# Reordering the first two rounds, moving the first slots' weight copies, and splitting the last loads of an attention and expert kernel

## The edit

In round one, TensorE's order becomes: transposes, link 1, attention of step 3, logits, link 2, the two gate products of step zero, prefix, link 3, an up product, link 4, an up product. Before, it was attention, transposes, logits, prefix, the four links and then the four products. ScalarE and VectorE follow in their orders; both down centrings of rounds zero and one come behind the chain's copies on ScalarE. Step zero's products wait only for the banks that they write. In later rounds one product (in round two, two of them) goes ahead of the prefix. Four weight copies per engine for the first slots move from behind the rounds into round seven on VectorE, and into round seven and between the last activations on ScalarE; the first two row transposes move between the last products. The last loads of `token_results` are issued in halves, one half of each step from each of two queues, instead of even steps from one and odd steps from the other.

```diff
-            for s in range(0, STEPS, 2):
-                sp.dma_start(tiles(first_y, s), res_v[:, s * G:(s + 1) * G, :]).then_inc(y_in[s], 16)
+            for s in range(STEPS):
+                sp.dma_start(tiles(first_y, s)[:, 0:G // 2], res_v[:, s * G:s * G + G // 2, :]).then_inc(y_in[s], 16)
...
@@ scalar
-            centre_down(0, 1)
             for i in range(1, STEPS):
+                if i == 1:
+                    xT_copy(1)
+                    chain_copy(1, 1, T1)
+                    squares(3)
+                    tanh(1)
+                    chain_copy(1, 3, R_sb)
+                    chain_copy(1, 4, A_sb)
+                    centre_down(0, 1)
+                    centre_down(1, 2)
+                    continue
                 if i >= 2:
                     for a in range(MC):
                         silu(i - 2, a)
                 if i + 2 < STEPS:
                     squares(i + 2)
                 xT_copy(i)
+                if i == STEPS - 1:
+                    act.wait_ge(gu_in, 32)
+                    gate_experts(0)
+                    weight_copy_of(0)
                 tanh(i)
                 if i >= 3:
                     ysh_copy(i - 3)
-                if i == 1:
-                    chain_copy(1, 1, T1)
-                    chain_copy(1, 3, R_sb)
-                    chain_copy(1, 4, A_sb)
                 centre_down(i, i + 1)
-            for i in range(STEPS - 2, STEPS):
-                for a in range(MC):
-                    silu(i, a)
+            silu(STEPS - 2, 0)
+            weight_copy_of(1)
+            silu(STEPS - 2, 1)
+            weight_copy_of(2)
+            silu(STEPS - 1, 0)
+            row_copy(0)
+            weight_copy_of(3)
+            silu(STEPS - 1, 1)
+            row_copy(1)
...
-            act.wait_ge(gu_in, 32)
-            gate_experts(0)
-            for r in range(AHEAD):
-                weight_copy_of(r)
-            for r in range(BEHIND):
-                row_copy(r)
             ysh_copy(DIRECT - 1)
+            row_copy(2)
...
@@ vector
-                if i + 2 < STEPS:
+                if 1 < i < STEPS - 2:
                     variance2(i + 2)
                 if i == 1:
                     xnT_copy(6)
+                if i == STEPS - 1:
+                    dve.wait_ge(gu_in, 32)
+                    up_experts(0)
+                    for r in range(AHEAD):
+                        up_copy(r)
                 choose(i)
                 if i == 1:
+                    head_blocks(1)
+                    variance2(3)
                     xnT_copy(7)
                 else:
                     hidden(i - 2, 1)
                 places(i)
-                if i == 1:
-                    head_blocks(1)
...
-            dve.wait_ge(gu_in, 32)
-            up_experts(0)
-            for r in range(AHEAD):
-                up_copy(r)
...
@@ tensor
                 if i == 0 and a == 0 and part == 0:
                     pe.wait_ge(shared_in, 48)
-                    pe.wait_ge(xnT_done, STEPS)
+                if i == 0 and a == 0:
+                    pe.wait_ge(xnT_done, STEPS - 1 + part)
                 if i == 0 and a == 1:
-                    for b in range(B):
-                        pe.wait_ge(chain_sb[b], 5)
+                    pe.wait_ge(chain_sb[part], 5)
...
             for i in range(1, STEPS):
+                if i == 1:
+                    rows_T(1)
+                    link(1, 1, S_sb[1][:], Wf)
+                    attention(3)
+                    logits(1)
+                    link(1, 2, Wf, T1[1][:])
+                    shared(0, 0, 0)
+                    shared(0, 1, 0)
+                    prefix(1)
+                    link(1, 3, Gm[1][:], mixT[:])
+                    shared(0, 0, 1)
+                    link(1, 4, LT[:], R_sb[1][:])
+                    shared(0, 1, 1)
+                    continue
                 if i + 2 < STEPS:
                     attention(i + 2)
                 rows_T(i)
-                if i >= 2:
-                    shared(i - 1, 0, 0)
+                shared(i - 1, 0, 0)
                 logits(i)
                 if i >= 3:
                     shared_down(i - 3)
+                shared(i - 1, 0, 1)
+                if i == 2:
+                    shared(i - 1, 1, 0)
                 prefix(i)
-                if i == 1:
-                    link(1, 1, S_sb[1][:], Wf)
-                    link(1, 2, Wf, T1[1][:])
-                    link(1, 3, Gm[1][:], mixT[:])
-                    link(1, 4, LT[:], R_sb[1][:])
-                    shared(0, 0, 0)
-                shared(i - 1, 0, 1)
-                shared(i - 1, 1, 0)
+                if i != 2:
+                    shared(i - 1, 1, 0)
                 shared(i - 1, 1, 1)
-            for a in range(MC):
-                shared(STEPS - 1, a, 0)
-                shared(STEPS - 1, a, 1)
...
+            shared(STEPS - 1, 0, 0)
+            shared(STEPS - 1, 0, 1)
+            pe.wait_ge(x1_done, STEPS * G)
+            row_T(0)
+            pe.wait_ge(place_c, STEPS * 3)
+            row_T(1)
+            shared(STEPS - 1, 1, 0)
+            shared(STEPS - 1, 1, 1)
...
-            pe.wait_ge(x1_done, STEPS * G)
-            pe.wait_ge(place_c, STEPS * 3)
+            shared_down(DIRECT - 1)
             load_experts(0)
-            row_T(0)
-            row_T(1)
-            shared_down(DIRECT - 1)
             pe.wait_ge(down_c, 2 * (E + 1))
             row_T(2)
```

More of the change, by code:

```diff
@@ L667, in centre_down, with row_copy, gate_experts, weight_copy_of @@
                 last.then_inc(down_c, 1)
+            def row_copy(r):
+                act.wait_ge(rowT_tr, r + 1)
+                after(act, slot_mm, r - 5)
+                nc.scalar.activation(xTr[r % 6][:], slot_ps[r % 8][:, 0:P], ACT.Copy).then_inc(xTr_done, 1)
+            gate_of = [act.alloc_register(f"gate_of{v}") for v in range(UNROLL)]
+            def gate_experts(j):
+                wait_tables(act, j)
+                act.reg_load(gate_of[0:length(j)], exp_i[0:1, group(j)])
+            def weight_copy_of(r):
+                at = 0
+                e = act.snap(gate_of[r % UNROLL], min_val=0, max_val=E - 1)
+                nc.scalar.activation(wcur[r % COPIES][:, at:at + M],
+                                     gu_f[:, bass.ds(e, 1), at:at + M].rearrange("p a m -> p (a m)"),
+                                     ACT.Copy).then_inc(act_cur, 1)
             act.wait_ge(consts, 1)
@@ L756, in _ @@
                 act.wait_ge(store_out[v], 16 * uses(v))
-            for s in range(1, STEPS, 2):
-                act.dma_start(tiles(first_y, s), res_v[:, s * G:(s + 1) * G, :]).then_inc(y_in[s], 16)
+            for s in range(STEPS):
+                act.dma_start(tiles(first_y, s)[:, G // 2:G], res_v[:, s * G + G // 2:(s + 1) * G, :]).then_inc(y_in[s], 16)
             act.wait_ge(route_consts, 1)
@@ L1032, in second_part, with up_experts, up_copy @@
                 ins.then_inc(tab2_c, 1)
+            up_of = [dve.alloc_register(f"up_of{v}") for v in range(UNROLL)]
+            def up_experts(j):
+                wait_tables(dve, j)
+                dve.reg_load(up_of[0:length(j)], exp_i[0:1, group(j)])
+            def up_copy(r):
+                e = dve.snap(up_of[r % UNROLL], min_val=0, max_val=E - 1)
+                nc.vector.tensor_copy(wcur[r % COPIES][:, M:2 * M],
+                                      gu_f[:, bass.ds(e, 1), M:2 * M].rearrange("p a m -> p (a m)")).then_inc(dve_cur, 1)
             variance2(0)
@@ L1413, in _ @@
                     add_shared(n)
-                pe.wait_ge(y_in[s], 16)
+                pe.wait_ge(y_in[s], 32)
                 add(n, first_y, False, True).then_inc(z_mm, 1)
```

## What the kernel has to compute

```
x = x + layernorm(attn(layernorm(x)))
x = x + layernorm(ffn(layernorm(x)))

def attn(y):                       # linear attention with a metric, no softmax
    proj = einsum('bwc,nck->bnwk', y, proj_nck)
    pm   = einsum('bnwk,nkl->bnwl', proj, metric)
    dots = einsum('bnwl,bnvl->bnwv', pm, proj)
    nudged = einsum('bnwv,bnvk->bnwk', dots, proj)
    return nudged.reshape(B, W, C) @ mixer_w.T + mixer_b

def ffn(x):
    logits = x @ gate_w.T
    idx    = top_k(logits + beta, 2)
    c      = sigmoid(logits at idx), scattered to the 8 experts
    h      = silu(x @ gate_proj_w[e]) * (x @ up_proj_w[e])     # for each e
    combined = sum over e of c[e] * (h @ down_proj_w[e])
    shared   = (silu(x @ shared_gate_w) * (x @ shared_up_w)) @ shared_down_w
    return combined + shared
```

## The kernel as it stood

| what | value |
| --- | --- |
| time, median of 3 runs | 261.04 us (260.26 to 261.21) |
| profiled execution, its own time | 261.35 us |
| its span in the trace | 259.6 us |
| TensorE matmul (PE) busy | 226.9 us, 87% |
| VectorE (DVE) busy | 166.6 us, 64% |
| ScalarE (ACT) busy | 133.4 us, 51% |
| GpSimd (POOL) busy | 144.8 us, 56% |

### Profiler output for the unedited kernel

The page is one execution under the profiler, slowest core; times in us unless marked ns, Lnnn a source line. Parts: engine busy times, 40 slices in busy tenths (PEclk is TensorE's granted clock), DMA queues, the critical chain, the costliest instruction groups (busy, mean ns, idle before and its releaser), DMA issues.

```text
span 259.6 us, 6068 instructions
## 1 busy us (share of the span) xinstructions
PE 226.9 (87%) x1521; PEld 182.1 (70%) x1521; DVE 166.6 (64%) x771; ACT 133.4 (51%) x501; POOL 144.8 (56%) x194
## 2 busy tenths in 40 slices
PE   8977884969899897977999999999999999998920
PEld 2855773443554443437999999999999999988410
DVE  3976877529388798763776566576666565530385
ACT  2957481351464435453656565656565656412671
POOL 8965655424365674340457767666577676771540
PEclk9999596595999999997999999999999999999995
DMA  6798000100000110633376524645555521113643
GB/s 171 225 299 233 0 21 22 44 0 21 21 33 21 35 42 23 145 116 75 93 191 199 164 86 151 187 137 137 135 144 155 145 82 43 52 38 105 257 165 122
DMA packets 28642, 28.13 MB, mean 108 GB/s; under 512 B 6827, under 2 KB 23605, under 8 KB 28608
## 3 DMA queue, kind: packets, MB, share of 16 engines
q1 hardware_dynamic: 23600, 18.16, 25.6%
q0 software_dynamic: 4064, 8.53, 9.5%
q10 hardware_dynamic: 944, 1.05, 1.2%
HBM read 15.50 MB, written 13.41 MB: 111 GB/s over the span
## 4 chain that ended last, share of the span: by engine, by line
PE 69%; DVE 15%; ACT 5%; POOL 3%; issue 3%; DMA 2%; DVEq 1%; POOLq 0%; SPq 0%
PE bank L1358 27%; PE bank L1370 12%; PE bank L1285 9%; PE bank L1182 3%; PE bank L1339 3%; PE bank L1258 3%; PE bank L1219 3%; PE bank L1166 3%; ACT work L634 2%; DVE ix L875 2%; DVE X L1153 2%; PE bank L1194 2%; POOL rstd L590 1%; DMA X<-token_results 1%; PE bank L1188 1%
## 5 line engine op out<-in xcount | busy, mean ns | idle before, releaser
L1358 PE MATMUL bank<-xTr,wcur 128*128 128x128 f32 x608 | 81.8, 278 | 2.9 <-DVE wcur L1086 2.9
L1358 PEld LDWEIGHTS bank<-xTr,wcur 128*128 128x128 f32 x608 | 75.5, 195 | 3.3 <-issue 3.3
L1108 DVE TENSOR_TENSOR work<-work,bank 128x256 f32<-128x256 f32 x76 | 31.9, 420 | 36.6 <-ACT work L737 36.6
L568 POOL DMA_INDIRECT higher_rows<-rowt x38 | 37.4, 984 | 30.0 <-DVE rowt L1096 17.1
L737 ACT ACTIVATE work<-bank 128x256 f32<-128x256 f32 x76 | 29.1, 383 | 45.2 <-PE bank L1358 44.5
L548 POOL DMA_INDIRECT lower_rows<-src,slot x32 | 31.6, 989 | 33.0 <-DVE src L901 25.7
L578 POOL DMA_INDIRECT token_results<-rowt x38 | 37.4, 983 | 16.8 <-issue 11.2
L1370 PE MATMUL bank<-down,work 128*128 x304 | 46.0, 275 | 0.0
L1370 PEld LDWEIGHTS bank<-down,work 128*128 128x128 f32 x304 | 39.7, 192 | 0.2 <-issue 0.2
L1285 PE MATMUL bank<-xT,gu_f 128*128 128x512 f32 x64 | 34.6, 676 | 0.0
L729 ACT ACTIVATE wcur<-gu_f 128x256 f32 x76 | 31.4, 417 | 3.7 <-issue 3.6
(11 more groups left out here) (194 smaller groups left out, 357.2 us busy)
## 6 DMA issues: line engine op xcount, KB each, us to landing
rowt<-higher_rows SPq DMA_DIRECT2D x38, 130.0 KB, 2.2
rowt<-lower_rows SPq DMA_DIRECT2D x38, 66.0 KB, 2.0
X<-n_L_attn_in_sequence_bwc SPq DMA_DIRECT2D x8, 256.0 KB, 4.1
out<-X SPq DMA_DIRECT2D x7, 256.0 KB, 2.5
higher_rows<-empty_row SPq DMA_DIRECT2D x8, 130.0 KB, 4.1
gu_f<-in_L_ffn_gate_proj_w SPq DMA_DIRECT2D x1, 1024.0 KB, 7.6
gu_f<-in_L_ffn_up_proj_w SPq DMA_DIRECT2D x1, 1024.0 KB, 10.1
down<-in_L_ffn_down_proj_w SPq DMA_DIRECT2D x8, 128.0 KB, 5.1
```

Of the source, the lines that this page charges most:

```text
L568: nc.gpsimd.indirect_dma_start(high_d, bass.IndirectOffsetOnAxis(ap=rowt[ring(r)][:, DEST:DEST + 1].bitcast(U32), axis=0), rowt[ring(r)][: ...
L1108: nc.vector.tensor_tensor(hid[r % 6], sgate[r % 4], slot_ps[r % 8][:, M:2 * M], ALU.mult).then_inc(slot_hid, 1)
L1358: last = mm(slot_ps[r % 8][:, n * P:(n + 1) * P], wcur[r % COPIES][:, n * P:(n + 1) * P], xTr[r % 6][:], start=True, stop=True)
```

## On the chip

Run time went down by 5.8%.

The changed kernel takes 245.57 us (median of 10 runs, 243.94 to 249.13) against 260.42 us for the kernel before on the same chips (median of 10, 258.01 to 265.98). The ratio is 0.942, 95% interval 0.937 to 0.946. The profiled execution took 244.85 us, with a span of 243.1 us against 259.6 us: 16.5 us less.

What follows compares the result with a forecast made beforehand. TensorE was taken to have the most work, but to stand still or run at half clock between dependent pieces. Gains of 9.5 + 1 + 4 + 0.5 = 15 us gave 246 us, range 241.5 to 252.5.

Steps and rivals of the forecast that it cites:

- round one: Round one: mask wait filled 2.14 us, eight matmuls at 0.45 instead of 0.66 us 1.7, links overlapped 3; about 7 us.
- round two: Round two: up to another 2.7 to 3.5 us if the clock holds, partly taken back by ScalarE's two down centrings.
- rounds three to seven: Rounds three to seven: one product in front of the prefix gains 1 us in all, VectorE being nearly full.
- first slots: First slots: the 2.92 us wait goes and the first three slots cost 1 to 1.5 us less; 4 us.
- rest of the slots: Stretch behind the changes: TensorE fills it to the end, so gains ahead shift the end; no gain of its own.
- last loads: Last loads, in halves: the first result tile comes sooner, 0.5 us, an estimate without a row.
- The way to a slower kernel: Rounds three to seven: new pauses keep half clock, 2.7 us each, 13.5 in all; about 267 us; slower given 0.04.

## Looking back

### Why the prediction was right

246 us was predicted and 245.57 us measured. The main cause of the gain is that TensorE no longer stands still in rounds one and two and ahead of the first slots, and it counts twice: most of the waits themselves go, and the granted clock no longer falls to 1.2 GHz behind them. Of the 16.5 us between the two traces 9.7 lie in rounds one and two (28.34 us before, 18.65 after) and 4.8 at the first slots. The kernel before with nothing but spare matmuls of zeros put into the waits of rounds one and two ran these rounds 5.6 us faster (and took 254.39 us against 260.69 us): that much is the clock alone. The other 4.1 us are waits that now hold useful work.

The terms, as the two traces show them:

| term | predicted, us | measured, us | from |
| --- | --- | --- | --- |
| round one | 7 | 6.9 | it takes 9.37 (35.36 to 44.73), not 16.25 (36.17 to 52.42) |
| round two | 2.5 | 2.8 | it takes 9.28, not 12.09 |
| rounds three to seven | 1 | 1.5 | 0.5 each in rounds three, four and seven |
| first slots | 4 | 4.8 | round seven's transposes to the fourth slot 20.77 with late copies, 16.01 with early ones |
| rest of the slots | 0 | 0.2 | last store lands at 219.44, not 236.39 |
| last loads | 0.5 | -0.45 | landing to end 23.66, not 23.21 |
| start of round one, outside the change | 0 | 0.8 | 35.36, not 36.17 |
| sum | 15 | 16.5 | |

- **Round one: waits and clock.** The step was that products fill the mask wait and the links, and run at 0.45 us a matmul instead of 0.66. With the four products alone put back behind the chain, the mask wait was 1.81 us again, the eight matmuls took 5.29 us instead of the 3.60 us that they take in a row at full clock (in the kernel before with spare matmuls), and round one took 12.90 us instead of 9.37. So half of its gain, 3.4 us, is there with the chain's earlier places alone; the products in the waits bring the other 3.5 us, and it is they that hold the clock. The Trainium skill, "TensorE: Matmul & The Clock Gate", section "What's actually happening", says that "the default state is throttled, and activity releases the throttle". On activity these traces agree: where TensorE was busy for 1.53 us of 4 the granted clock fell (0.57, and 0.50 in the stretch behind), and with spare matmuls in the same waits, 3.82 us busy of 4, it stayed at 1.00.
- **Round two.** The step was a gain of 2.7 to 3.5 us if the clock holds, cut to 2.5 for two centrings of weights that now stand ahead of the sums of squares on ScalarE. Measured 2.8. The centrings do cost something: ScalarE works without a pause from 43.52 us until its copy of the transposes, and TensorE waits 0.88 us for that copy, not 0.42. The clock holds because of round two's own order: it held there even when, with step zero's products back behind the chain, round one had lost it. It is not safe, though: the trace with the slots' copies put back shows a dip in round two, four matmuls in 3.48 us instead of 1.96, though round two lost only 0.3 us by it.
- **Rounds three to seven.** The step was 1 us in all, since VectorE is nearly full there. A product ahead of the prefix took away TensorE's 0.32 us wait for the mask, worth 0.5 us in each of rounds three and four. Nothing came of it in rounds five and six (9.53 and 8.99 us in both traces), and TensorE's wait for VectorE's rows in round seven grew from 0.38 to 1.24 us. Behind that wait round seven gave another 0.5 us: with the order of the rounds put back alone, its transposes to the fourth slot took 16.50 us instead of 16.01. So it was 1.5 us, half as much again.
- **First slots.** Right mechanism, sized somewhat low: 4 predicted, from a wait of 2.92 us and 1 to 1.5 us of clock; 4.8 measured. With the copies and row transposes put back behind the rounds, the 2.93 us wait and the slots of 1.7 to 1.9 us returned, 3.1 us to the first slot and 4.8 us to the fourth, and the kernel took 249.51 us. The part that was mis-sized most is the clock over the first three slots: 1.7 us (they take 4.71 us with the wait ahead of them and 3.04 without).
- **Last loads.** The one step with the wrong sign: 0.5 us gained was predicted, and 0.45 us was lost. No row stood behind that term. The first result tile did come sooner, 2.99 us behind the last store instead of 3.82, but I had left out who issues the halves. ScalarE issues eight of them instead of four, about 0.48 us each, ahead of its 1.28 us table load and the first squares. With whole loads put back the stretch from the last store to the end was 23.2 us again, not 23.7; with the halves kept and the table loaded ahead of them it was 22.8. Each of these two values rests on one run; the kernel before, also with whole loads, had 23.2 us too.
- **The way to a slower kernel**, new pauses in rounds three to seven at half clock, did not happen: the granted clock was 1.00 from 54 to 95 us.

The mechanism was right in every term but the last loads; that the sum of 15 us meets the difference of the medians (14.9 us) almost exactly is luck. By the traces the change itself brought 15.7 us: the first slots were 0.8 us too low, rounds three to seven 0.5, round two 0.3 and the rest of the slots 0.2, the last stage was 0.95 us too high. And single runs of either kernel spread over 5 to 8 us, the granted clock of a run going from 0.943 to 0.979 in the changed kernel as its time went from 249.1 to 243.9 us.

### What to carry to other kernels

Price a wait of TensorE twice: its length, and what the matmuls behind it lose at the lower clock; here, in rounds one and two, the second was the larger part (5.6 of 9.7 us), and independent products moved into the wait recover both. Placing the links of a dependent chain early, between other work, gave half of round one's gain by itself (3.4 of 6.9 us). To learn which share is the clock, put spare matmuls of nothing into the waits and leave the rest alone. Before splitting transfers, look at what the issuing engine has to do next: ScalarE's issues came 0.48 us apart, and a faster first landing (0.8 us) turned into a later start (0.5 us).

### What I had not expected of the hardware

- A clock dip did not carry over to a round whose own waits were short: in the run with step zero's products behind the chain the granted clock was 0.50 from 40 to 44 us, 0.70 in the mean from 44 to 48 us and 1.00 from 48 us on, and round two kept it. Both rounds had been expected to fall.
- The clock fell behind shorter waits than the one for the mask. In the kernel before the granted clock was 0.76 from 40 to 41 us and 0.50 from 41 us on: TensorE had waited 1.28 us, done eight 8-column matmuls and only begun the 2.14 us wait. With the order of the rounds put back, the same instructions kept 1.00 until 42 us, past the end of that wait, and had 0.71 in the next microsecond. And the dip in round two (granted clock 0.59 from 50 to 51 us) began while TensorE was busy, over a microsecond behind a wait of 0.88 us.
- The same instructions in the same order can lose the clock in one run and keep it in another (round two, 3.48 against 1.96 us for four matmuls; and in the first stage the clock was back at 1.00 by 28 us in the changed kernel's trace, and only at 38 us in that of the run with whole loads, whose round one started 4.2 us later).
- The table load took 1.28 us, and the next ScalarE instruction began 0.01 us behind it. The Trainium skill, "ScalarE: Activation LUTs", section "What ACT_TABLE_LOAD costs", gives 1283 ns for the load, which agrees, and a drain of 1380 ns beside it, of which this trace shows nothing at this place, where ScalarE had only been issuing transfers.
